# Mixture-of-experts block: the down projection as three full-precision products in place of nine products of rounded parts

## The diff under test

The down projection multiplies `hT` and the last 256 columns of `wexp` directly in full precision. The rounded weights cover gate and up only, and the activations are not split. `wexp` is now read by the down products, so its reload waits for these (`ob_ps`) and no longer for the split (`wl_ready`); the write of `whi` waits for the up products of four experts before and no longer for the down products.

```diff
--- before.py
+++ after.py
@@ -22,7 +22,8 @@
 RW = D + NE + NE // 2
 IXC = 2 * (D + NE)
 SKIP = 0x6000
-WW = DC * 2 * INTER + D
+W13 = DC * 2 * INTER
+WW = W13 + D
 EPS = 1e-5
 SCALE = float(HD) ** -0.5
 LOW = -1e30
@@ -155,9 +156,8 @@
 
             pt = [[esb(f"pt{h}_{i}", [P, 3 * P]) for i in range(4)] for h in range(2)]
 
-        whi, wlo = ([sb(f"w{n}{i}", [P, WW], fp32r) for i in range(4)] for n in ("hi", "lo"))
+        whi, wlo = ([sb(f"w{n}{i}", [P, W13], fp32r) for i in range(4)] for n in ("hi", "lo"))
         xhi, xlo = ([sb(f"x{n}{i}", [P, DC, CAP], fp32r) for i in range(2)] for n in ("hi", "lo"))
-        hhi, hlo = ([sb(f"h{n}{i}", [P, CAP], fp32r) for i in range(2)] for n in ("hi", "lo"))
         sg = [sb(f"sg{i}", [P, CAP]) for i in range(2)]
         hT = [sb(f"hT{i}", [P, CAP]) for i in range(2)]
         osb = [sb(f"osb{i}", [P, CAPT, D]) for i in range(4)]
@@ -199,7 +199,7 @@
         xt_in = [sem(f"xt_in{i}") for i in range(4)]
         tx_ps = [sem("tx0_ps"), sem("tx1_ps")]
         xh_ready, xl_ready = ([sem(f"x{n}{c}_ready") for c in range(DC)] for n in "hl")
-        wh_ready, wl_ready, hh_ready, hl_ready = sem("wh_ready"), sem("wl_ready"), sem("hh_ready"), sem("hl_ready")
+        wh_ready, wl_ready = sem("wh_ready"), sem("wl_ready")
         g_ps, u_ps, sg_ready, h_ready = sem("g_ps"), sem("u_ps"), sem("sg_ready"), sem("h_ready")
         oa_ps, ob_ps, oa_out, ob_out = sem("oa_ps"), sem("ob_ps"), sem("oa_out"), sem("ob_out")
         sent, tw_ready = [sem(f"sent{i}") for i in range(4)], sem("tw_ready")
@@ -339,7 +339,7 @@
                 used = q * 4 + (k - 3)
                 if not isinstance(q, int):
                     row, wrow, used = sp.snap(row), sp.snap(wrow), sp.snap(used)
-                sp.wait_ge(wl_ready, used)
+                sp.wait_ge(ob_ps, used)
                 sp.dma_start(wexp[k][:, :], experts.rearrange("e p w -> (e p) w")[bass.ds(wrow, P), :])\
                     .then_inc(w_in[k], 16)
                 if isinstance(q, int) and q == 1:
@@ -356,7 +356,7 @@
             sp.wait_ge(ov_stored, 16)
             total = sp.value_load(over_table[0:1, 3:4], min_val=0, max_val=MAX_OVER)
             sp.wait_ge(tw_ready, NE - 3)
-            sp.wait_ge(wl_ready, NE - 3)
+            sp.wait_ge(ob_ps, NE - 3)
             with sp.If(total > 0):
                 with sp.Fori(0, total) as t:
                     row = sp.value_load(over_table[bass.ds(t, 1), 0:1], min_val=0, max_val=NE * REG - P)
@@ -652,14 +652,12 @@
             pe.wait_ge(slots_ready, NB)
             pe.matmul(ps_x0[:, 0:NE], ones_b[:, :], seen[:, :], start=True, stop=True).then_inc(cnt_ps, 1)
 
-            def split_product(dst, w_at, x_at, w_parts, x_parts, chunks, swap=False):
+            def split_product(dst, w_at, x_at, w_parts, x_parts, chunks):
 
                 for c in range(chunks):
                     for i, j in TERMS:
-                        a, b = w_parts[i][w_at(c)], x_parts[j][x_at(c)]
-                        if swap:
-                            a, b = b, a
-                        last = pe.matmul(dst, a, b, start=(c == i == j == 0), stop=(c == chunks - 1 and i == 1))
+                        last = pe.matmul(dst, w_parts[i][w_at(c)], x_parts[j][x_at(c)],
+                                         start=(c == i == j == 0), stop=(c == chunks - 1 and i == 1))
                 return last
 
             def turn(q, k):
@@ -692,15 +690,13 @@
                                       lambda c: (slice(None), c, slice(0, CAP)),
                                       (whi[k], wlo[k]), (xhi[k % 2], xlo[k % 2]), DC).then_inc(done, 1)
                 if n > 0:
-                    wait(pe, hl_ready, e)
+                    wait(pe, h_ready, e)
                     wait(pe, oa_out, e - 2)
                     wait(pe, ob_out, e - 2)
                     kk = (k - 1) % 4
                     for j in range(CAPT):
                         dst = ps_oa[kk % 2][0:PT, j * D:(j + 1) * D] if j < 2 else ps_ob[kk % 2][0:PT, 0:D]
-                        o = split_product(dst, lambda c: (slice(None), slice(DC * 2 * INTER, WW)),
-                                          lambda c: (slice(None), slice(j * PT, (j + 1) * PT)),
-                                          (whi[kk], wlo[kk]), (hhi[kk % 2], hlo[kk % 2]), 1, swap=True)
+                        o = pe.matmul(dst, hT[kk % 2][:, j * PT:(j + 1) * PT], wexp[kk][:, W13:WW], start=True, stop=True)
                         if j == 1:
                             o.then_inc(oa_ps, 1)
                     o.then_inc(ob_ps, 1)
@@ -725,7 +721,7 @@
                                           start=(c == 0), stop=(c == DC - 1))
                     o.then_inc(v_gu, 1)
                     pe.wait_ge(v_h, t + 1)
-                    pe.matmul(ps_oa[0][:, 0:D], hT[0][:, 0:P], wexp[0][:, DC * 2 * INTER:WW],
+                    pe.matmul(ps_oa[0][:, 0:D], hT[0][:, 0:P], wexp[0][:, W13:WW],
                               start=True, stop=True).then_inc(v_o, 1)
 
 
@@ -835,8 +831,8 @@
 
             def w_out(q, k):
                 act.wait_ge(w_in[k], (q + 1) * 16)
-                wait(act, ob_ps, q * 4 + (k - 3))
-                act.copy(whi[k][:, :], wexp[k][:, :]).then_inc(wh_ready, 1)
+                wait(act, u_ps, q * 4 + (k - 3))
+                act.copy(whi[k][:, :], wexp[k][:, 0:W13]).then_inc(wh_ready, 1)
 
             x_out(0, 0)
             w_out(0, 0)
@@ -851,10 +847,6 @@
                     act.activation(sg[k % 2][:, :], ps_g[:, 0:CAP], ACT.Silu).then_inc(sg_ready, 1)
                 if n < NE - 2:
                     w_out(*after(*after(q, k)))
-                if n < NE:
-                    act.wait_ge(h_ready, e + 1)
-                    wait(act, ob_ps, e - 1)
-                    act.copy(hhi[k % 2][:, :], hT[k % 2][:, :]).then_inc(hh_ready, 1)
                 if n > 0:
                     kk = (k - 1) % 4
                     act.wait_ge(oa_ps, e)
@@ -1124,7 +1116,7 @@
 
             def w_out(q, k):
                 dve.wait_ge(wh_ready, q * 4 + k + 1)
-                dve.tensor_tensor(wlo[k][:, :], wexp[k][:, :], whi[k][:, :].bitcast(fp32),
+                dve.tensor_tensor(wlo[k][:, :], wexp[k][:, 0:W13], whi[k][:, :].bitcast(fp32),
                                   ALU.subtract).then_inc(wl_ready, 1)
 
             x_out(0, 0)
@@ -1141,9 +1133,6 @@
                     dve.tensor_tensor(hT[k % 2][:, :], sg[k % 2][:, :], ps_u[:, 0:CAP], ALU.mult).then_inc(h_ready, 1)
                     if n < NE - 2:
                         w_out(*after(*after(q, k)))
-                    dve.wait_ge(hh_ready, e + 1)
-                    dve.tensor_tensor(hlo[k % 2][:, :], hT[k % 2][:, :], hhi[k % 2][:, :].bitcast(fp32),
-                                      ALU.subtract).then_inc(hl_ready, 1)
                     if n >= 4:
                         dve.wait_ge(sent[k], earlier_sends(q))
                     dve.tensor_copy(tok[k][0:PT, :],
```

## The computation

```python
def step(acc, inp):
    w13_e, w2_e, c = inp
    g = x @ w13_e[:INTER].T
    u = x @ w13_e[INTER:].T
    h = jax.nn.silu(g) * u
    o = h @ w2_e.T
    return (acc + c[:, None] * o, None)
out0 = jnp.zeros_like(x)
out, _ = jax.lax.scan(step, out0, (w13, w2, combine.T))
```

## The kernel as it stood

| | |
|---|---|
| median of 3 runs | 691.81 us (691.2 to 695.95) |
| the profiled execution | 694.85 us, span 693.0 us |
| PE busy | 491.6 us (71%) |
| PE weight loads | 438.5 us (63%) |
| DVE busy | 480.3 us (69%) |
| ACT busy | 384.0 us (55%) |
| POOL busy | 351.6 us (51%) |
| DMA, mean | 246 GB/s |

### Profiler output for the unedited kernel

How to read it: one execution, slowest core, us unless ns; L and a number is a source line. 1 busy time by engine, 2 the same in 40 slices (tenths; PEclk the granted TensorE clock), 3 DMA queues, 4 the chain that set the end, 5 groups by cost and what they waited for, 6 DMA issues and landing times.

```text
span 693.0 us, 13605 instructions
## 1 busy us (share of the span) xinstructions
PE 491.6 (71%) x3705; PEld 438.5 (63%) x3705; DVE 480.3 (69%) x1230; ACT 384.0 (55%) x1159; POOL 351.6 (51%) x338
## 2 busy tenths in 40 slices
PE   2397948888989898872389798898988898820000
PEld 1385838667868687651389798888988888810000
DVE  5355646748687777667287778787777777718998
ACT  2165746647778687641377586776777776600000
POOL 6410000027735446377777777777777777760000
PEclk9769987979899999995599999999999999955555
DMA  8999999998677778433799898888988888529882
GB/s 284 220 348 274 323 265 323 310 263 246 192 166 193 164 199 160 177 147 136 215 312 295 246 299 263 275 290 263 280 278 257 276 282 268 179 76 386 307 288 101
DMA packets 74561, 170.25 MB, mean 246 GB/s; under 512 B 12841, under 2 KB 38876, under 8 KB 72480
## 3 DMA queue, kind: packets, MB, share of 16 engines
q1 hardware_dynamic: 57072, 129.97, 64.0%
q0 software_dynamic: 17456, 39.89, 16.7%
HBM read 89.00 MB, written 86.17 MB: 253 GB/s over the span
## 4 chain that ended last, share of the span: by engine, by line
DMA 32%; PE 23%; DVE 19%; issue 12%; POOL 6%; SPq 4%; ACT 3%; POOLq 1%; DVEq 1%; ACTq 0%
DMA pairs<-osb,tok 20%; DVE pair_sum L1182 8%; POOL pairs L428 5%; DMA parts<-q_parts 5%; PE bank L555 4%; PE bank L490 3%; PE bank L515 3%; PE bank L508 3%; DMA k_stack<-parts 3%; PE bank L540 2%; PE bank L662 2%; ACT pr L780 2%; DMA parts<-k_parts 2%; PE bank L473 2%; DVE nm L989 1%
## 5 line engine op out<-in xcount | busy, mean ns | idle before, releaser
L428 POOL DMA_INDIRECT pairs<-osb,tok x192 | 203.6, 1061 | 58.6 <-issue 57.0
L419 POOL DMA_INDIRECT routed<-rows,slots x128 | 126.3, 987 | 192.8 <-DMA routed<-pad_rows 112.6
L780 ACT ACTIVATE pr<-bank,nm 128x256 f32<-128x256 f32 (+1 forms) x256 | 103.9, 418 | 80.7 <-DVE nm L989 80.7
L515 PE MATMUL bank<-k_stack,q_stack 128*128 128x256 f32 (+1 forms) x256 | 71.5, 358 | 47.3 <-DMA k_stack<-parts 27.0
L989 DVE TENSOR_REDUCE nm<-bank 128x2 f32<-128x512 f32 x64 | 44.1, 689 | 71.3 <-PE bank L517 70.7
L515 PEld LDWEIGHTS bank<-k_stack,q_stack 128*128 128x128 f32 x256 | 54.6, 217 | 55.1 <-issue 27.8
L662 PE MATMUL bank<-xhi,whi 128*128 128x336 f32 x256 | 87.9, 343 | 0.0
L662 PE MATMUL bank<-xhi,wlo 128*128 128x336 f32 x256 | 83.2, 325 | 0.0
L662 PE MATMUL bank<-xlo,whi 128*128 128x336 f32 x256 | 82.8, 323 | 0.0
L672 PE MATMUL bank<-cst,xt 112*128 112x112 f32 x384 | 49.6, 266 | 44.1 <-DVE xlo L1122 24.8
L672 PEld LDWEIGHTS bank<-cst,xt 112*128 112x128 f32 x384 | 39.7, 143 | 51.1 <-DVE xlo L1122 27.8
(11 more groups left out here) (163 smaller groups left out, 1274.8 us busy)
## 6 DMA issues: line engine op xcount, KB each, us to landing
routed<-pad_rows SPq DMA_DIRECT2D x64, 462.0 KB, 10.3
xt<-routed SPq DMA_DIRECT2D x64, 462.0 KB
wexp<-experts_dram SPq DMA_DIRECT2D x65, 384.0 KB, 3.3
xall<-pairs SPq DMA_DIRECT2D x8, 1024.0 KB, 6.0
rows<-pairs SPq DMA_DIRECT2D x8, 1024.0 KB, 5.8
q_stack<-parts SPq DMA_DIRECT2D x48, 128.0 KB
k_stack<-parts SPq DMA_DIRECT2D x48, 128.0 KB
parts<-q_parts SPq DMA_DIRECT2D x8, 512.0 KB, 4.1
```

The lines of the kernel that those rows point to most:

```text
L419: pool.indirect_dma_start(out=routed, out_offset=bass.IndirectOffsetOnAxis(ap=slots[:, t, k:k + 1], axis=0), in_=rows[:, t, :], in_offset= ...
L428: pool.indirect_dma_start(out=pairs, out_offset=bass.IndirectOffsetOnAxis(ap=tok[k][0:PT, j:j + 1], axis=0), in_=osb[k][0:PT, j, :], in_of ...
L515: pe.matmul(dst[:, h * n:(h + 1) * n], qs[:, 2 * s + h, queries], ks[:, 2 * s + h, 0:n], start=True, stop=False)
L780: last = act.activation(dst[s % 2][:, h, :], src[:, h * n:(h + 1) * n], ACT.Exp, bias=nm[:, s % 2, maxima + h:maxima + h + 1], scale=1.0, ...
```

## Timing with the edit

New time over old: 1.0598, so slower.

The changed kernel takes 734.69 us (median of 4 runs, 732.45 to 738.81), the kernel before 693.82 us on the same chip (691.2 to 695.95): a ratio of 1.0598, 95% interval 1.0525 to 1.067. It is about 6% slower, 40.9 us.

A forecast was written before the change was run, and what follows sets the result against it. The prediction took a load loop of two experts to bound the expert stage: at 4.6 us an expert, 0.5 us over GpSimd's pace, sixty experts add about 30 us. It forecast 719 us, range 692 to 742 us.

The forecast's parts named there:

- GpSimd set the pace before: Expert stage before the change: GpSimd's three sends per expert take 4.09 us, and GpSimd never waits for anyone.
- What is removed lies off the path: Expert stage: ScalarE loses a 0.47 us cast, VectorE 0.50 us, each a third of weight rounding or its subtraction; none limiting.
- rival: Expert stage: rows land under 3.7 us, loop hides, sends fall from 1.06 to 0.94 us; 672 us; faster by over 1%: 0.10.
- The longer down products: TensorE, expert stage: three full-precision products take 1.44 us, 0.39 more; TensorE needs about 3.9 us, still under 4.09.
- The rows just in time before: Token rows' load before the change: issued at 497.75, waited for at 503.00, 5.25 us later, so already just in time.
- The loop of two experts: Down product's end, weights' issue, rows' issue, landing, turn, gate and up, down: 8.5 to 9.7 us for two experts.
- the stretch from the end of the down products to the rows in place: In the two-expert loop: 0.6 us from weights' issue to rows' issue, then a landing of 4.0 to 5.2 us.
- TensorE's part of the loop: In the two-expert loop: turn 0.53, gate and up 1.94, down 1.44 us.
- its own sum: Whole kernel: 4.6 us an expert, 0.5 over GpSimd's pace, adds about 30 us over sixty experts; the forecast said 719.

## Afterwards

### Why the prediction was right in direction and short in size

**The main cause is the moved wait, not the changed products.** The change lets the down products read the load buffer, so the load of the weights four experts on must wait for them, and the load of the token rows, issued behind it in the same queue, waits too. With the down weights copied out of that buffer, and so the old early wait, the three full-precision products gave 675.27 us in place of 734.69. With that wait alone put into the kernel of nine products, 692.21 us became 729.24 and 733.49 in the two executions compared. With only the two loads swapped, so that the rows are issued before the wait, the changed kernel took 688.39 us. The moved wait thus costs 59 us in the kernel with the three full-precision products (734.69 less 675.27). 46 of them go when only the rows no longer stand behind it (734.69 less 688.39); the other 13 (688.39 less 675.27) I put down to the weights themselves coming late, as the chain of the kernel with the loads swapped does, but no run shows this by itself. The changed products and the split left out give 17 us (692.21 less 675.27), but only while the wait is the old one: in the kernel of nine products the moved wait costs 37 to 41 us and not 59, and under that wait the kernels with either kind of products end close together (729.24 and 733.49 against 734.69 us). What is left is the measured loss of some 41 us. (The changed kernel ran on another chip than the three experiments; the kernel before differed by 1.6 us between them.) The loop is in the trace: end of down products, issues of weights and rows 0.84 us, landing 4.58, start 0.23, transposes 0.77, gate and up 1.87, down 1.31, together 9.6 us for two experts, and TensorE waited for rows in 40 of 42 experts (35.9 of 200 us).

**GpSimd set the pace before: right.** Its sends and their gaps filled the stage at the forecast's 4.09 us an expert (4.07 from the first silu to the last). With the down weights copied out, and so the old wait back, it set the pace again, at 3.85 us.

**What is removed lies off the path: wrong in one point.** The casts and subtractions on ScalarE and VectorE were indeed not on the chain. But GpSimd's sends, which were, became shorter, from 1,058 to 962 ns in the changed kernel and 977 ns in the copying one. Three sends an expert save 3 x 0.081 = 0.24 us there, about 16 us over 64 experts, close to the 17 us that the copying kernel gained. The removed subtractions had held the sends up: a send that begins while VectorE subtracts two tiles in SBUF takes longer (the last section has the rows). The prediction had this only as a part of its rival, and the rival's other half, that the rows land under 3.7 us, did not come: they took 4.58. With the loop opened by hand, by the copy, the kernel did come near the rival's 672 us, at 675.27.

**The longer down products: right.** 1.44 us were forecast for three, from a projection of the attention stage; the timeline has 1.46 us with the end of the last one (the chain gives them 1.31, as it counts from the end of the product before). TensorE's work of 3.95 us in a turn of the loop was not what limited: the copying kernel has the same products and ran an expert in 3.85 us. There, though, TensorE was busy for 79.27 of 80 us (400 to 480 us), and in the two kernels with 0.50 us more on VectorE, where the sends were shorter still, for all but 0.29 of 80 us: TensorE, with the longer products in it, is the next limit, at some 3.75 us an expert.

**The rows just in time before: read from one case.** The prediction took it that the rows were already just in time, from one load waited for 5.25 us after its issue. In 200 us TensorE waited for rows once, for 0.4 us:

```profile
PE bank L672 <- DMA xt<-routed: 0.4, 1, 0.4
```

The rows of the four experts before that one had been issued 5.5 to 6.7 us ahead of their transposes. The slack was small, and the moved wait used it up (after the change TensorE waited in 40 of 42 experts), so the conclusion stood.

**The loop of two experts: right, and mis-sized.** The forecast was 4.3 to 4.9 us an expert with 4.6 as the likely value; the chain showed 9.59 / 2 = 4.8, the count of sends 4.72, and the silus from first to last 4.77. The mis-sized term is the stretch from the end of the down products to the rows in place: 0.6 + about 4.7 us forecast (what 4.6 us an expert leave for the landing), 0.84 + 4.58 + 0.23 = 5.65 measured, 0.2 us an expert. TensorE's part of the loop was forecast at 3.91 us and took 3.95. An expert cost 0.70 us more than before (4.77 less 4.07), not 0.5, and over 63 steps this is 44 us. The profiled executions differ by less, 37.6 us, because the first silu came 2.8 us earlier (342.5 in place of 345.3 us) and the end 3.9 us sooner after the last one. The forecast of 719 us also stood below its own sum (30 us more than before is 722 to 724) for no reason read from a row; 734.69 us lies inside the range of 692 to 742.

**TensorE and the clock.** In the changed kernel the waits did not bring the clock down: in 400 to 480 and 480 to 560 us the granted clock was 1.00 of full speed, the 2.4 GHz level, with PE busy 66.66 and 66.78 of 80 us, against 0.99 and 0.98 before. With the wait alone it was 1.00 and 0.96, with PE busy 63.67 and 62.37 us.

**The load behind compute.** The Trainium skill, page "DMA: Bandwidth & Descriptors", section "Rules for kernel authors", says to issue a DMA early, do the compute, and wait on its semaphore late, so that the fixed cost overlaps. By that rule, the trace agrees: the same 462 KB took 5.1 us to land in the copying kernel, longer than the 4.6 us of the changed one, and TensorE waited only 1.0 us for them in 200 us, because they were issued early.

### What to carry to other kernels

When an operand is read straight from a load buffer in place of a copy made from it, the reload waits for the last reader: find how many experts (or tiles) ahead the load was issued before and after, and add up the loop from that last reader over issue and landing back to it. Look also at what stands behind the waiting load in its queue; here it was the neighbour, not the weights themselves, that cost most, and swapping the two loads was worth 46 us. A change can hold a gain and a loss at once: separating them (a copy on an engine with spare time) turned 6% slower into 2.6% faster. And where an operation may hold up another, look at single rows and at what ran beside them: the mean send had hidden what lengthens a send.

### What the runs showed of the hardware

The time that GpSimd spends on one indirect send of 112 rows is not constant: 940 to 950 ns for most, and up to 2.18 us for some, 1,058 ns in the mean before and 946 to 988 ns in the kernels without the split of the down operands. With the split and a lighter DMA load (the wait alone) it was still 1,040 ns:

```profile
L428 POOL DMA_INDIRECT pairs<-osb,tok x126 | 131.1, 1040 | 70.2 <-issue 39.5 <-DVE osb L1157 30.5 <-ACT osb L863 0.3
```

So it does not go with the bytes in flight (DMA busy share 0.76 and 0.73 there, 0.89 and 0.86 before, 0.94 and 0.95 with the copy, where a send took 977 ns). What lengthens a send is a VectorE instruction with both inputs in SBUF that runs as the send begins. A long one of the kernel before, one of the copying kernel, and one of the kernel with the added operation in SBUF that began just ahead of such an instruction and was not held up:

```profile
499.11 0.95 DVE L1127 TENSOR_TENSOR wlo<-wexp,whi 128x768 fp32r<-128x768 f32 x1
499.13 2.17 POOL L428 DMA_INDIRECT pairs<-osb,tok  x1 [0.30 <-issue]
499.98 0.50 DVE L1145 TENSOR_TENSOR hlo<-hT,hhi 128x336 fp32r<-128x336 f32 x1
...
500.57 0.68 DVE L1121 TENSOR_TENSOR wlo<-wexp,whi 128x512 fp32r<-128x512 f32 x1
500.63 1.44 POOL L429 DMA_INDIRECT pairs<-osb,tok  x1 [0.30 <-issue]
...
486.98 0.94 POOL L430 DMA_INDIRECT pairs<-osb,tok  x1 [0.30 <-issue]
487.07 0.69 DVE L1122 TENSOR_TENSOR wlo<-wexp,whi 128x512 fp32r<-128x512 f32 x1
```

The seven traces have 918 sends from 400 to 580 us. 126 began while VectorE ran such an instruction (`wlo`, `hlo` or the added one) with more than 0.14 us of it left, and 120 of these were long, over 0.97 us. Of the other 792, three were. The same operation added in two forms gives the same picture: with both inputs in SBUF it held up all three sends that began so beside it, with one input in PSUM none of 40. The excess in the lines is the time to the end of VectorE's work in SBUF less 0.13 us: `wlo` and `hlo` end 1.35 us after the first send's start, and it took 1.23 us longer than 0.94; the second has 0.62 and 0.50 us. Before, 42 of 132 sends were long, with the copy 16 of 140: `hlo` is gone, and `wlo` takes 0.69 in place of 0.96 us.

The Trainium skill, page "GPSIMD Engine Reference", section "Key points", says that GpSimd shares its SBUF interfaces with VectorE and contends with VectorE instructions that have two SBUF inputs. By that rule, the trace agrees, for the moment in which a send begins.
